# The own term of the attention scores as four diagonal products on TensorE

## The chip, the core and the metric

One core of a Trainium2 chip runs the whole layer as one program. The metric is device time in microseconds from the start to the end of one execution. TensorE does the matrix products, VectorE and ScalarE the work between them, GpSimd part of the elementwise work on data in SBUF, and DMA queues bring weights and store the result.

## What is computed

A layer of two parts over 8 sequences of 256 tokens with 256 features, in FP32: x + attention(layernorm(x)), and then x + feed-forward(layernorm(x)) with weights that are packed in 4 bits. The change lies in the attention, 16 heads of 128 rows each. Its core is a scan with two decaying states:

```python
def step(carry, xs):
    Sk, Sv = carry
    q_t, k_t, v_t, w_t, g_t, b_t = xs
    gt = jnp.exp(g_t)
    bw = b_t[:, :, None] * w_t
    Sk = Sk * gt[:, :, None, :] + k_t[..., :, None] * bw[:, :, None, :]
    Sv = Sv * gt[..., None] + bw[..., None] * v_t[:, :, None, :]
    s = jnp.einsum('bhd,bhdm->bhm', q_t, Sk) * SCALE
    a = jax.nn.softmax(s, axis=-1)
    o_t = jnp.einsum('bhm,bhmd->bhd', a, Sv)
    return ((Sk, Sv), o_t)
```

The scores s of a token have a term of each earlier token, weighed by the decay between the two, and a term of the token itself without decay: its own q times its own k, times its row of w. This last one is the own term.

## The kernel before, in words

A tile is two sequences of one head, 512 tokens as four chunks of 128 columns. There are 16 heads x 4 tiles = 64 steps. The scan isn't run token by token: decays and sources are doubled over eight levels (level 0 pairs neighbours, level 7 joins the two halves of a sequence), and each level gives one pair of score products and one pair of mix products.

The steps are pipelined. In one step four tiles are under way: a (projections, convolutions, its own q k products), b (scores, levels 0 to 7), c (softmax done, its mixes, levels 0 to 7) and d (output). The order of the work on each engine is written out by hand in a function `step` for each engine, and semaphores tie the engines together; every engine runs its queue in that order. The loop's body holds four steps, one for each tile of a head, so an engine passes the loop's branch once in four steps.

What the change and the prediction speak of, in the order of a step:

- TensorE's `step` begins with tile c: it transposes the finished scores sT into the PSUM bank `sbk` (L984), when VectorE's last addition into sT is done (`add_done`). Then come four products that finish the output of tile d (L989 to L992), projections (L923, L918), low-rank products (L999, L1034), column sums (L1008, L1009), the transposes of the exponentials e into `sbk` again (L1015), the output projection (L1025), and the loop over levels: a score product (L955, level 7 L960), the turn of the next level (L940) and a mix product (L974). The Q projection stands behind the mix of level 1; it waits for VectorE's taps of W. Behind the mix of level 6 stand the own products of tile a (L1062, q times k for each chunk, into `sbk`). L1075 and L1076 end the step.
- VectorE, in the loop over levels, multiplies the score product (L577, level 0 L572), adds it to sT (L586), and copies the mix product under a mask (L598). Between them stand the convolution taps (L561). Behind level 7, for tile b, it waits for the transposes and forms the scores: four operations (L674), one for each chunk, w_tok times the diagonal number alpha plus the bank. Then the maximum (L678) and its negative (L680). Then og (L686) and den_eps (L689) of tile c. Then, for tile a, it draws alpha out of a_own (L698, four multiplications by the identity with a sum along the row) and merges two pieces of a_own under a mask (L703). The merge leaves the diagonal as it was. Early in the next step stand the taps of V (L561), ms (L614) and the products prods of e with w_tok (L624).
- ScalarE copies `sbk` to a_own with the scale rho (L847) late in a step, squares the outputs (L868), and takes the exponential of the scores with the negative maximum as bias (L875).
- GpSimd cuts a_own into the masked pieces a_lev (L489) once the merge is done, grows the levels (L478, L481), and weighs the transposed exponentials for each level (L498, `weigh`), behind rho (L527, L532) for levels 6 and 7.

Of the kernel before, what the change touches and what calls it, by code (L numbers as in the profile page):

```python
# [192 lines left out]
def attention(nc, sem, norm, args):  # L193
# [5 lines left out]
    with ctx:  # L199
# [3 lines left out]
        def bank(name):  # L203
# [42 lines left out]
        a_next = sb("a_next", [P, 2, NS, P])  # L246
        alpha = sb("alpha", [P, 2, NC])
        a_lev = sb("a_lev", [P, 7, NS, P])
# [3 lines left out]
        sT = sb("sT", [P, TT])  # L252
        scores = sb("scores", [P, NC, P])
        top = sb("top", [P, NC])
# [46 lines left out]
        x_full, x_read, zero_done, add_done = sem("x_full"), sem("x_read"), sem("zero_done"), sem("add_done")  # L301
        alpha_ready, scores_ready, own_mix_ready, diag_done = (
            sem(n) for n in ("alpha_ready", "scores_ready", "own_mix_ready", "diag_done"))
        s_full, top_ready, negtop_ready, exp_done = sem("s_full"), sem("top_ready"), sem("negtop_ready"), sem("exp_done")
# [63 lines left out]
        with nc.Block() as block:  # L368
# [172 lines left out]
            def _(dve):  # L541
# [4 lines left out]
                def step(dve, a, b, c, d):  # L546
# [70 lines left out]
                    if c is not None:  # L617

                        at_least(dve, exp_done, c.times(1, 1))
                        at_least(dve, tok_read, c.times(1, 1))  # L620
                        at_least(dve, alpha_ready, c.times(1, 1))
                        at_least(dve, diag_done, c.times(1))
# [28 lines left out]
                    for k in range(LV):  # L651
                        if b is not None:
                            score(k)
                            if k >= 2:
                                add(k - 1)
                            if k == LV - 1:
                                add(k)
                        if c is not None:
                            mix(k)
                        if k == 3 and a is not None:  # L660
                            at_least(dve, wss_ready, a.times(1, 1))
                            at_least(dve, rho1_ready, a.times(1))
                            dve.tensor_scalar(rho0[:, :], wss[:, :], 1e-6, None, ALU.add).then_inc(rho0_ready, 1)
                        for n, back in taps_after.get(k, ()):
                            if back == 1 and a is not None and a.u == 0:
                                dve.wait_ge(taps_in[n], a.times(4, 16))
                            tap_back(a, n, back)
                    if b is not None:

                        at_least(dve, s_full, b.times(1, 1))  # L670
                        at_least(dve, alpha_ready, b.times(1, 1))
                        at_least(dve, exp_done, b.times(1))
                        for ch in range(NC):
                            last = dve.scalar_tensor_tensor(scores[:, ch, :], w_tok[:, b.u % 2, ch, :], alpha[:, b.u % 2, ch:ch + 1],  # L674
                                                            sbk[:, ch * P:(ch + 1) * P], ALU.mult, ALU.add)
                        last.then_inc(scores_ready, 1)
                        at_least(dve, scores_ready, b.times(1, 1))
                        dve.tensor_reduce(top[:, :], scores[:, :, :], AX.X, ALU.max).then_inc(top_ready, 1)  # L678
                        at_least(dve, top_ready, b.times(1, 1))
                        dve.tensor_scalar(neg_top[:, :], top[:, :], -SCALE, None, ALU.mult).then_inc(negtop_ready, 1)  # L680
# [11 lines left out]
                    if a is not None:  # L692

                        at_least(dve, own_mix_ready, b.times(1) if b is not None else 0)
                        at_least(dve, scores_ready, a.times(1, -1))
                        at_least(dve, own_read, a.times(1, 1))
                        for ch in range(NC):
                            last = dve.scalar_tensor_tensor(prods[:, ch, :], a_own[:, ch, :], 1.0, ident[:, :],  # L698
                                                            ALU.mult, ALU.mult, accum_out=alpha[:, a.u % 2, ch:ch + 1])
                        last.then_inc(alpha_ready, 1)  # L700
                        at_least(dve, alpha_ready, a.times(1, 1))
                        dve.sem_inc(mix_seen, 1)
# [6 lines left out]
            def _(act):  # L709
# [18 lines left out]
                def step(act, a, b, c, d):  # L728
# [112 lines left out]
                    if a is not None:  # L841
                        at_least(act, rho_ready, a.times(1, 1))
                        at_least(act, own_full, a.times(1, 1))
                        at_least(act, cut_done, a.times(2))
                        at_least(act, alpha_ready, a.times(1))
                        for ch in range(NC):
# [22 lines left out]
                    if b is not None:  # L869
# [4 lines left out]
                        for ch in range(NC):  # L874
                            last = act.activation(e[:, ch, :], scores[:, ch, :], ACT.Exp,  # L875
                                                  bias=neg_top[:, ch:ch + 1], scale=SCALE,
# [6 lines left out]
            def _(pe):  # L883
# [24 lines left out]
                def step(pe, a, b, c, d):  # L908
# [69 lines left out]
                    if c is not None:  # L978

                        at_least(pe, add_done, c.times(LV - 1, LV - 1))  # L980
                        at_least(pe, own_read, c.upto(2))
                        at_least(pe, et_read, c.times(1))
                        for ch in range(NC):
                            last = pe.transpose(sbk[:, cols(ch)], sT[:, cols(ch)], ident[:, :])  # L984
                        last.then_inc(s_full, 1)
# [356 lines left out]
```

## Time and profile before

| what | value |
|---|---|
| median of 3 runs | 2535.86 us (2532.87 to 2536.3) |
| the profiled execution, its own time | 2533.48 us |
| its span, first to last instruction | 2532.0 us |
| mean granted clock of TensorE | 0.977 of full speed |
| TensorE busy | 2161.7 us, 85% of the span, 11776 instructions |
| VectorE busy | 1852.2 us, 73%, 4684 instructions |
| ScalarE busy | 1655.8 us, 65% |
| GpSimd busy | 1446.0 us, 57% |
| DMA | 22.38 MB, mean 9 GB/s |

The attention takes the first 2100 us or so of the span, the feed-forward part the rest. No engine is busy all the time and the DMA queues hardly at all, so the shares say little here: in a pipeline of this kind what matters is, at each place of a step, which engine the others wait for. The timelines of one step show that.

### The profile page before, as it was taken

The page shows a single profiled execution, that of the slowest core. Times are in us where ns is not written, and L with a number is a line of the kernel's source. Part 1 is how long each engine was busy: PE and PEld are TensorE (multiplying, and loading weights), DVE is VectorE, ACT ScalarE, POOL GpSimd, SP SyncE. Part 2 cuts the span into 40 slices and gives each one's busy share as a digit, 9 for nine tenths or more (in the row PEclk, how much of TensorE's full clock was granted, in tenths as well). Part 3 has the DMA queues.
Part 4 walks back from the last instruction along what each step waited for, and adds up shares of the span by engine and source line. Part 5 has one row for each costly group of instructions (what it writes and reads, how often), then busy time and mean ns, then how long its engine had stood idle before and what let it go on. Part 6 is the DMA issues. An engine that isn't in the chain of part 4 may idle for free. (4 is left out here: it accounts for less than half of the span.)

```text
span 2532.0 us, 48447 instructions
## 1 busy us (share of the span) xinstructions
PE 2161.7 (85%) x11776; PEld 1596.5 (63%) x11776; DVE 1852.2 (73%) x4684; ACT 1655.8 (65%) x3946; POOL 1446.0 (57%) x1780
## 2 busy tenths in 40 slices
PE   6788888888888888888888888888888884889999
PEld 4566666666666666666666666666666663455555
DVE  3688888888888888888888888888888885641111
ACT  3777777777777777777777777777777761331111
POOL 3566666666676767676666666666666662210000
PEclk8899999999999999999999999999999995899999
DMA  1000000000000000000000000000000002000000
GB/s 51 1 11 4 11 4 10 4 10 4 10 4 10 4 10 4 10 4 10 4 10 4 10 4 10 4 10 4 10 4 10 4 1 53 1 0 9 8 8 8
DMA packets 46927, 22.38 MB, mean 9 GB/s; under 512 B 18305, under 2 KB 45441, under 8 KB 46721
## 3 DMA queue, kind: packets, MB, share of 16 engines
q1 hardware_dynamic: 46720, 20.55, 3.0%
q14 instruction: 190, 1.55, 0.2%
q8 instruction: 17, 0.28, 0.0%
HBM read 18.44 MB, written 2.10 MB: 8 GB/s over the span
## 5 line engine op out<-in xcount | busy, mean ns | idle before, releaser
L561 DVE SCALAR_TENSOR_TENSOR conv<-pj,taps,conv 128x510 f32<-128x510 f32 (+2 forms) x768 | 577.3, 752 | 79.2 <-ACT conv L756 64.5
L478 POOL TENSOR_TENSOR scan<-halves,scan 128x256 f32<-128x256 f32 x448 | 333.2, 744 | 408.7 <-ACT halves L746 408.6
L955 PE MATMUL xb<-a_lev,lT 128*128 128x128 f32 x1792 | 302.1, 291 | 169.3 <-issue 121.3
L955 PEld LDWEIGHTS xb<-a_lev,lT 128*128 128x128 f32 x1792 | 241.2, 192 | 293.7 <-issue 152.6
L923 PE MATMUL pj<-normT,w_in 128*128 128x512 f32 x768 | 371.9, 607 | 41.3 <-DVE conv L561 39.5
L489 POOL TENSOR_TENSOR a_lev<-a_own,masks 128x768 f32<-128x768 f32 (+1 forms) x128 | 264.7, 2089 | 227.9 <-DVE a_own L703 227.9
L498 POOL TENSOR_TENSOR eP<-eT,halves 128x256 f32<-128x256 f32 x448 | 348.9, 785 | 0.0
L974 PE MATMUL xb<-eP,halves 128*128 128x128 f32 x1792 | 294.4, 287 | 46.1 <-POOL eP L498 27.6
L481 POOL TENSOR_TENSOR scan<-halves 128x256 f32<-128x256 f32 x448 | 311.1, 694 | 0.0
L746 ACT ACTIVATE halves<-scan 128x512 f32<-128x512 f32 x448 | 298.4, 666 | 1.4 <-POOL scan L481 1.4
L598 DVE COPY_PREDICATED mix_own<-masks,xb 128x256 f32<-128x256 uint32 x448 | 271.0, 605 | 24.7 <-PE xb L974 22.5
L974 PEld LDWEIGHTS xb<-eP,halves 128*128 128x128 f32 x1792 | 237.3, 193 | 80.4 <-DVE mix_own L598 51.4
L756 ACT ACTIVATE conv<-pj,taps 128x512 f32<-128x512 f32 x256 | 173.5, 683 | 159.7 <-PE pj L923 95.1
L577 DVE TENSOR_TENSOR part<-xb,halves 128x256 f32<-128x256 f32 x384 | 160.4, 418 | 92.6 <-PE xb L955 75.4
L1223 DVE TENSOR_TENSOR inter<-gelu,ffn 128x512 f32<-128x512 f32 x64 | 44.0, 687 | 250.3 <-PE ffn L1310 250.3
L923 PEld LDWEIGHTS pj<-normT,w_in 128*128 128x128 f32 x768 | 131.8, 191 | 150.6 <-issue 100.2
L586 DVE TENSOR_TENSOR sT<-sT,part 128x256 f32<-128x256 f32 x448 | 217.5, 486 | 6.6
L777 ACT ACTIVATE lT<-lb 128x256 f32<-128x256 f32 x512 | 193.8, 378 | 40.6 <-PE lb L940 27.5
L1263 ACT ACTIVATE gelu<-ffn 128x512 f32<-128x512 f32 x64 | 38.1, 595 | 243.4 <-PE ffn L1302 243.3
L940 PE MATMUL lb<-ident,halves 128*128 128x128 f32 x896 | 172.6, 274 | 1.4 <-DVE ms L615 0.7
L732 ACT ACT_TABLE_LOAD x128 | 164.2, 1283 | 2.2
L847 ACT ACTIVATE a_own<-sbk,rho 128x128 f32<-128x128 f32 x256 | 73.2, 369 | 108.0 <-PE sbk L1062 108.0
(147 smaller groups left out, 4552.5 us busy)
## 6 DMA issues: line engine op xcount, KB each, us to landing
w_in<-in_L_attn_Ww SPq DMA_DIRECT2D x16, 128.0 KB, 2.2
w_in<-in_L_attn_Wk SPq DMA_DIRECT2D x16, 128.0 KB, 2.2
w_in<-in_L_attn_Wq SPq DMA_DIRECT2D x16, 128.0 KB, 2.2
w_in<-in_L_attn_Wv SPq DMA_DIRECT2D x16, 128.0 KB, 2.2
wo_raw<-in_L_attn_Wo SPq DMA_DIRECT2D x16, 128.0 KB, 2.0
out<-resid SPq DMA_DIRECT2D x4, 512.0 KB, 2.9
resid<-in_L_attn_hidden_states SPq DMA_DIRECT2D x1, 1536.0 KB, 8.2
wf<-in_L_attn_Wf SPq DMA_DIRECT2D x16, 64.0 KB, 1.9
```

The costliest lines, as they stand in the source:

```text
L478: pool.tensor_tensor(walk(line, 0, (2 * h, P // h), (TT + h, 2), (1, h)), packed(half(i, k)[:, 0:SEQ], k), walk(line, h, (2 * h, P // h), ...
L481: pool.tensor_tensor(walk(line, SEQ, (2 * h, P // h), (TT + h, 2), (1, h)), packed(half(i, k)[:, SEQ:TT], k), walk(half(i, k), 2 * h - 1, ...
L489: pool.tensor_tensor(walk(a_lev[:, low], 0, (NS * P, n), (1, NS * P)), walk(a_own[:, 2], 0, (0, n), (1, NS * P)), walk(masks[:, low, 0], 0 ...
L498: pool.tensor_tensor(packed(eP[:, k, :], k), picked(eT[:, :], k), right(c, k), ALU.mult).then_inc(ep_done, 1)
L561: dve.scalar_tensor_tensor(dst, src, taps[:, n, KW - 1 - back:KW - back], dst, ALU.mult, ALU.add).then_inc(conv_done, 1)
L586: dve.tensor_tensor(picked(sT[:, :], k), picked(sT[:, :], k), packed(part[:, k % 2, :], k), ALU.add).then_inc(add_done, 1)
L598: dve.copy_predicated(picked(mix_own[:, :, :].rearrange("p c q -> p (c q)"), k), mask_all(k).bitcast(U32), packed(xb[1][:, 0:SEQ], k)).the ...
L746: act.activation(packed(half(i, k), k), moved(i, k), ACT.Copy).then_inc(keep_done, 1)
L777: act.activation(lT[:, k % 3].rearrange("p c m -> p (c m)"), lb[:, 0:NS * P], ACT.Copy).then_inc(lev_read, 1)
L923: last = pe.matmul(pj[n % 2][:, :], w_in[:, n, k, :], normT[:, k, cols(a.u, TT)], start=(k == 0), stop=(k == KT - 1))
L955: last = pe.matmul(xb[0][:, cols(n)], lT[:, k % 3, n, :], a_lev[:, k, n, :], start=True, stop=True)
L974: last = pe.matmul(xb[1][:, cols(n)], left(c, k, n if k < 7 else 1 - n), eP[:, k, cols(n)], start=True, stop=True)
```

## The change

The own term moves from VectorE to TensorE. VectorE makes own_diag, the four chunks of a_own with all but their diagonals set to zero, by one multiplication with the identity behind level 5 of tile b. TensorE multiplies own_diag with w_tok, four products into `sbk`, and then adds the scores to it by four products of sT with the identity into the same bank, in place of the transposes. The maximum and the exponential read the bank. The operations that drew out alpha and formed the scores are gone, with their tensors and semaphores.

```diff
-        alpha = sb("alpha", [P, 2, NC])
+        own_diag = sb("own_diag", [P, NC, P])
-        scores = sb("scores", [P, NC, P])
...
+                        if k == 5 and b is not None:
+
+                            at_least(dve, merged, b.times(1, 1))
+                            at_least(dve, s_full, b.times(1))
+                            dve.tensor_tensor(own_diag[:, :, :], a_own[:, :, :], ident_all(), ALU.mult
+                                              ).then_inc(own_diag_ready, 1)
...
                         at_least(dve, s_full, b.times(1, 1))
-                        at_least(dve, alpha_ready, b.times(1, 1))
+                        dve.tensor_reduce(top[:, :], sbk[:, :].rearrange("p (c m) -> p c m", c=NC), AX.X, ALU.max
+                                          ).then_inc(top_ready, 1)
+                        at_least(dve, top_ready, b.times(1, 1))
                         at_least(dve, exp_done, b.times(1))
-                        for ch in range(NC):
-                            last = dve.scalar_tensor_tensor(scores[:, ch, :], w_tok[:, b.u % 2, ch, :], alpha[:, b.u % 2, ch:ch + 1],
-                                                            sbk[:, ch * P:(ch + 1) * P], ALU.mult, ALU.add)
-                        last.then_inc(scores_ready, 1)
-                        at_least(dve, scores_ready, b.times(1, 1))
-                        dve.tensor_reduce(top[:, :], scores[:, :, :], AX.X, ALU.max).then_inc(top_ready, 1)
-                        at_least(dve, top_ready, b.times(1, 1))
...
-                        for ch in range(NC):
-                            last = dve.scalar_tensor_tensor(prods[:, ch, :], a_own[:, ch, :], 1.0, ident[:, :],
-                                                            ALU.mult, ALU.mult, accum_out=alpha[:, a.u % 2, ch:ch + 1])
-                        last.then_inc(alpha_ready, 1)
-                        at_least(dve, alpha_ready, a.times(1, 1))
...
-                            last = act.activation(e[:, ch, :], scores[:, ch, :], ACT.Exp,
+                            last = act.activation(e[:, ch, :], sbk[:, ch * P:(ch + 1) * P], ACT.Exp,
...
-                        at_least(pe, add_done, c.times(LV - 1, LV - 1))
+                        at_least(pe, own_diag_ready, c.times(1, 1))
+                        at_least(pe, tok_read, c.times(1, 1))
                         at_least(pe, own_read, c.upto(2))
                         at_least(pe, et_read, c.times(1))
                         for ch in range(NC):
-                            last = pe.transpose(sbk[:, cols(ch)], sT[:, cols(ch)], ident[:, :])
+                            pe.matmul(sbk[:, cols(ch)], own_diag[:, ch, :], w_tok[:, c.u % 2, ch, :], start=(ch == 0), stop=False)
+                        at_least(pe, add_done, c.times(LV - 1, LV - 1))
+                        for ch in range(NC):
+                            last = pe.matmul(sbk[:, cols(ch)], sT[:, cols(ch)], ident[:, :], start=False, stop=(ch == NC - 1))
                         last.then_inc(s_full, 1)
```

How it moves instructions, at three places. The line numbers of the changed kernel are a few lower than those of the kernel before. Each row is one instruction as the program has it; an FP32 product here is two records in the trace, a transpose one.

TensorE, between the last mix of one step and the output products of the next, before:

```order
L974 MATMUL xb<-eP,scan 128x128 [waits ep_done,mix_read]
L974 MATMUL xb<-eP,scan 128x128
L1075 MATMUL ob<-mix_own,v_rho 128x128 [waits og_done,vt_read,mix_read]
L1076 MATMUL ob<-mix_own,v_rho 128x128
L984 MATMUL sbk<-ident,sT 128x128 [waits et_read,own_read,add_done]
L984 MATMUL sbk<-ident,sT 128x128 x3
L989 MATMUL ob<-mix_own,v_rho 128x128 [waits mix_read]
```

and now:

```order
L966 MATMUL xb<-eP,scan 128x128 [waits ep_done,mix_read]
L966 MATMUL xb<-eP,scan 128x128
L1071 MATMUL ob<-mix_own,v_rho 128x128 [waits og_done,vt_read,mix_read]
L1072 MATMUL ob<-mix_own,v_rho 128x128
L977 MATMUL sbk<-w_tok,own_diag 128x128 [waits own_read,et_read,tok_read,own_diag_ready]
L977 MATMUL sbk<-w_tok,own_diag 128x128 x3
L980 MATMUL sbk<-ident,sT 128x128 [waits add_done]
L980 MATMUL sbk<-ident,sT 128x128 x3
L985 MATMUL ob<-mix_own,v_rho 128x128 [waits mix_read]
```

The four own products stand ahead of the wait for VectorE's last addition, and the transposes have become products behind it.

VectorE, from level 5 to the first operation of level 6, before:

```order
L577 TENSOR_TENSOR part<-xb,halves 128x256 [waits add_done,keep_done]
L586 TENSOR_TENSOR sT<-sT,part 128x8x2x16 [waits add_done,x_read]
L598 COPY_PREDICATED mix_own<-masks,xb 128x4x2x32 [waits mix_full,mix_read]
L53 REGISTER_ALU
L53 REGISTER_ALU [waits x_full]
L577 TENSOR_TENSOR part<-xb,halves 128x256 [waits add_done,keep_done]
```

and now:

```order
L576 TENSOR_TENSOR part<-xb,halves 128x256 [waits add_done,keep_done]
L585 TENSOR_TENSOR sT<-sT,part 128x8x2x16 [waits add_done,x_read]
L597 COPY_PREDICATED mix_own<-masks,xb 128x4x2x32 [waits mix_full,mix_read]
L666 TENSOR_TENSOR own_diag<-a_own,ident 128x512 [waits s_full,merged]
L53 REGISTER_ALU
L53 REGISTER_ALU [waits x_full]
L576 TENSOR_TENSOR part<-xb,halves 128x256 [waits add_done,keep_done]
```

One multiplication has come in between the mix copy of level 5 and the score operation of level 6.

VectorE, from the end of the levels to the end of the step, before:

```order
L674 SCALAR_TENSOR_TENSOR scores<-w_tok,alpha,sbk 128x128 [waits exp_done,alpha_ready,s_full]
L674 SCALAR_TENSOR_TENSOR scores<-w_tok,alpha,sbk 128x128 x3
L678 TENSOR_REDUCE top<-scores 128x4 [waits scores_ready]
L680 TENSOR_SCALAR neg_top<-top 128x4 [waits top_ready]
L686 TENSOR_TENSOR og<-ob,gate 128x512 [waits y_full,gate_read,osq_done]
L689 SCALAR_TENSOR_TENSOR den_eps<-den 128x4 [waits ms_ready,exp_done]
L698 SCALAR_TENSOR_TENSOR prods,alpha<-a_own,ident 128x128 [waits own_read,scores_ready,own_mix_ready]
L698 SCALAR_TENSOR_TENSOR prods,alpha<-a_own,ident 128x128 x3
L703 COPY_PREDICATED a_own<-below,a_own 128x256 [waits alpha_ready]
```

and now:

```order
L675 TENSOR_REDUCE top<-sbk 128x4 [waits s_full]
L679 TENSOR_SCALAR neg_top<-top 128x4 [waits exp_done,top_ready]
L685 TENSOR_TENSOR og<-ob,gate 128x512 [waits y_full,gate_read,osq_done]
L688 SCALAR_TENSOR_TENSOR den_eps<-den 128x4 [waits ms_ready,exp_done]
L695 COPY_PREDICATED a_own<-below,a_own 128x256 [waits own_read]
```

Eight operations are gone, and the merge waits for ScalarE's copy of a_own alone.

## Rows read from the trace of the kernel before

**Rows 1.** Timeline of TensorE (start us, duration us, engine, line, operation, [idle before <- releaser]).
```profile
1043.06 0.65 PE L984 MATMUL sbk<-ident,sT 128*128 128x128 f32 x4 [0.66 <-DVE sT L586]
...
1056.82 0.71 PE L955 MATMUL xb<-a_lev,lT 128*128 128x128 f32 x4 [0.82 <-DVE resid L643]
...
1075.30 0.39 PE L1076 MATMUL ob<-mix_own,v_rho 128*128 128x128 f32 x2
...
1076.17 0.66 PE L984 MATMUL sbk<-ident,sT 128*128 128x128 f32 x4 [0.48 <-DVE sT L586]
...
1076.66 0.39 PE L989 MATMUL ob<-mix_own,v_rho 128*128 128x128 f32 x2
...
1088.89 0.66 PE L974 MATMUL xb<-eP,halves 128*128 128x128 f32 x4
...
1092.45 1.99 PE L923 MATMUL pj<-normT,w_in 128*128 128x512 f32 x4 [0.58 <-DVE conv L561]
...
1103.55 0.68 PE L974 MATMUL xb<-eP,halves 128*128 128x128 f32 x4 [0.44 <-POOL eP L498]
...
1104.07 1.06 PE L1062 MATMUL sbk<-qT,kT 128*128 128x128 f32 x8
...
1104.96 0.61 PE L1067 MATMUL fb<-qT,kT 128*128 128x128 f32 x4
...
1107.40 0.66 PE L984 MATMUL sbk<-ident,sT 128*128 128x128 f32 x4 [0.49 <-DVE sT L586]
```

**Rows 2.** Timeline of VectorE, the same three steps.
```profile
1045.74 0.69 DVE L686 TENSOR_TENSOR og<-ob,gate 128x512 f32<-128x512 f32 x1
...
1047.50 0.45 DVE L703 COPY_PREDICATED a_own<-below,a_own 128x256 f32<-128x256 uint32 x1 [0.15 <-DVE prods L698]
...
1050.72 1.53 DVE L561 SCALAR_TENSOR_TENSOR conv<-pj,taps,conv 128x510 f32<-128x510 f32 x2 [2.78 <-ACT conv L756]
...
1053.59 0.89 DVE L624 SCALAR_TENSOR_TENSOR prods<-e,w_tok 128x128 f32<-128x128 f32 x1
...
1071.04 0.44 DVE L598 COPY_PREDICATED mix_own<-masks,xb 128x256 f32<-128x256 uint32 x1
...
1076.86 1.12 DVE L674 SCALAR_TENSOR_TENSOR scores<-w_tok,alpha,sbk 128x128 f32<-128x128 f32 x4 [0.41 <-PE sbk L984]
...
1084.17 1.35 DVE L624 SCALAR_TENSOR_TENSOR prods<-e,w_tok 128x128 f32<-128x128 f32 x1
...
1089.81 1.30 DVE L598 COPY_PREDICATED mix_own<-masks,xb 128x256 f32<-128x256 uint32 x1
...
1095.77 0.44 DVE L598 COPY_PREDICATED mix_own<-masks,xb 128x256 f32<-128x256 uint32 x1
...
1096.10 1.51 DVE L561 SCALAR_TENSOR_TENSOR conv<-pj,taps,conv 128x508 f32<-128x508 f32 x2
...
1102.36 0.45 DVE L598 COPY_PREDICATED mix_own<-masks,xb 128x256 f32<-128x256 uint32 x1
...
1103.43 0.94 DVE L586 TENSOR_TENSOR sT<-sT,part 128x256 f32<-128x256 f32 x1
```

**Rows 3.** Timeline of ScalarE, the square of the outputs in the ordinary step.
```profile
1077.75 0.60 ACT L868 ACTIVATE o_sq<-ob 128x512 f32<-128x512 f32 x1
```

**Rows 4.** Timeline of GpSimd, the end of both steps and one tie.
```profile
1053.54 0.80 POOL L498 TENSOR_TENSOR eP<-eT,halves 128x256 f32<-128x256 f32 x1
...
1071.36 0.20 POOL L532 TENSOR_TENSOR rho<-rho,beta 128x4 f32<-128x4 f32 x1 [0.35 <-POOL rho L527]
...
1071.51 0.73 POOL L498 TENSOR_TENSOR eP<-eT,halves 128x256 f32<-128x256 f32 x1
...
1102.68 0.73 POOL L498 TENSOR_TENSOR eP<-eT,halves 128x256 f32<-128x256 f32 x1
...
1103.36 0.73 POOL L498 TENSOR_TENSOR eP<-eT,scan 128x256 f32<-128x256 f32 x1
```

**Rows 5.** Waits (engine, what waited, releaser: us in total, times, longest us).
```profile
PEld sbk L984 <- issue: 12.7, 15, 0.8
```

More of the change, by code:

```diff
@@ L301, in attention @@
         x_full, x_read, zero_done, add_done = sem("x_full"), sem("x_read"), sem("zero_done"), sem("add_done")
-        alpha_ready, scores_ready, own_mix_ready, diag_done = (
-            sem(n) for n in ("alpha_ready", "scores_ready", "own_mix_ready", "diag_done"))
+        own_diag_ready, own_mix_ready, diag_done = (
+            sem(n) for n in ("own_diag_ready", "own_mix_ready", "diag_done"))
         s_full, top_ready, negtop_ready, exp_done = sem("s_full"), sem("top_ready"), sem("negtop_ready"), sem("exp_done")
@@ L620, in step @@
                         at_least(dve, tok_read, c.times(1, 1))
-                        at_least(dve, alpha_ready, c.times(1, 1))
                         at_least(dve, diag_done, c.times(1))
@@ L692, in step @@
                     if a is not None:
-                        at_least(dve, own_mix_ready, b.times(1) if b is not None else 0)
-                        at_least(dve, scores_ready, a.times(1, -1))
                         at_least(dve, own_read, a.times(1, 1))
-                        for ch in range(NC):
-                            last = dve.scalar_tensor_tensor(prods[:, ch, :], a_own[:, ch, :], 1.0, ident[:, :],
-                                                            ALU.mult, ALU.mult, accum_out=alpha[:, a.u % 2, ch:ch + 1])
-                        last.then_inc(alpha_ready, 1)
-                        at_least(dve, alpha_ready, a.times(1, 1))
                         dve.sem_inc(mix_seen, 1)
@@ L844, in step @@
                         at_least(act, cut_done, a.times(2))
-                        at_least(act, alpha_ready, a.times(1))
+                        at_least(act, own_diag_ready, a.times(1))
                         for ch in range(NC):
```

## The prediction

> **What bounds the kernel now.** I read the page first, for where the time lies, then the timelines of TensorE, VectorE, ScalarE and GpSimd over one iteration of the attention loop, then the waits. The loop runs 15 iterations of four steps; one step scores one tile of 512 tokens. The iteration repeats with hardly any spread, so I work with one ordinary step (TensorE's L984 at 1076.17 to the next L984 at 1107.40, 31.23 us) and with the step behind the loop's branch (1043.06 to 1076.17, 33.11 us) [rows 1]. Of the four steps of an iteration three are ordinary.
>
> In the ordinary step the reader is to see three stretches.
>
> First, from L984 on TensorE runs without a wait to the first mix product (L974, 1088.89). VectorE takes that product at 1089.81, 0.92 us later [rows 1, 2]. Where VectorE is known to be waiting, it starts 0.69 us after the first of four passes (L984 at 1076.17, scores at 1076.86). So TensorE is ahead of VectorE here by only 0.92 - 0.69 = 0.23 us. **This 0.23 is all the room that TensorE has.** Behind it VectorE's convolution taps release the Q projection (L923, 1092.45, waited 0.58 for VectorE) [rows 1].
>
> Second, the projection starts two chains. On one, VectorE's score and mix operations alternate with TensorE. The other goes over ScalarE and GpSimd and ends with the weighing for level 6 (1102.68), for which TensorE's mix product at 1103.55 waited 0.44 us [rows 1, 4].
>
> Third, from there TensorE runs on until L1076, whose two passes start at 1075.30 in the row before our step. It then stands until VectorE's last addition lets L984 go [rows 1].
>
> **TensorE's new work.** Four FP32 products of 128x128 are eight records: L1062 starts at 1104.07 and the line behind it at 1104.96, so 0.89 us, 0.111 us a pass. The four transposes of L984 are four records, 0.49 us to the start of L989 [rows 1]. The change turns the transposes into ordinary products with the identity, so eight passes in place of four, and puts eight passes for the own term ahead of them. Their operands are ready: own_diag is made at level 5, and the copy of a_own that they wait for lies ahead of the last mix. So they start when L1076's two passes are over, at 1075.30 + 0.22 = 1075.52. Eight passes end at 1076.41 and the next eight at 1077.30. L989 started at 1076.66, so all that follows on TensorE comes 0.64 us later. Of the added 12 x 0.111 = 1.33 us, 0.69 us falls into the old wait.
>
> The Trainium skill (TensorE: Matmul & The Clock Gate, section Terms) calls the transpose mode four times faster for FP32, which speaks against giving it up. The rows show a factor of two, by counts of records of equal pitch; the four would be the last rival below.
>
> **VectorE's savings.** It loses the four score operations (1.12 us at L674) and the four that draw out the diagonal, with the wait behind them: from og at 1045.74 to the merge at 1047.50 are 1.76 us, of which og takes 0.69, so about 1.07 us goes [rows 2]. It gains one 128x512 multiplication. I cost it at 0.69 us, what og takes at that size [rows 2]. The maximum and ScalarE's exponential now read a PSUM bank. No row shows either in that form, so I bound each between 0 and 0.1 us, either sign, and take 0. The cover is the square of the outputs (0.60 us), which starts 1.09 us behind L989 and is delayed by TensorE's 0.64 us: it now ends at 1077.75 + 0.64 + 0.60 = 1078.99, later than the maximum that starts near 1077.4, and sets when the exponential starts [rows 1, 3]. If that is late by 0.1 us, VectorE's taps behind it are, inside VectorE's own gain. The merge comes earlier and with it GpSimd's masks. VectorE's stretched product at L624 (1.35 us) loses its stretch [rows 2]. All this brings VectorE earlier to the first mix, and there it meets TensorE 0.64 us later. VectorE's gain ends in a wait.
>
> **Ordinary step:** 0.64 - 0.23 = +0.41 us, at the first mix, and both chains behind the projection move with it.
>
> **Step behind the branch.** TensorE's first instruction there is held by its own sequencer, 15 times, 0.8 us each [rows 5], so the own products can't use the wait: they start near 1043.06, and all sixteen passes end at 1044.84, 1.29 us later than the transposes did. The square then runs from 1045.93 to 1046.53 and og follows at 1046.58. The merge, without the diagonal's four operations, comes at 1046.58 + 0.69 = 1047.27 in place of 1047.50. VectorE then waits 2.78 us across the branch [rows 2]; I take that as fixed, so the taps start 0.23 us earlier. VectorE sets the pace of this step (TensorE waited 0.82 us for it at 1056.82 [rows 1]), so the step gains 0.23 us, less what own_diag costs.
>
> **own_diag at level 5.** VectorE starts an instruction about 0.34 us after a mix copy of this size (1095.77 to 1096.10 [rows 2]). So own_diag is ready at 1102.36 + 0.34 = 1102.70 in the ordinary step, where GpSimd's weighing has begun at 1102.68 [rows 2, 4]. Two such operations don't run together: the addition at 1103.43, 0.07 us behind a weighing at 1103.36, took 0.94 us and ended after it [rows 2, 4]. In the tie at 1053.54 and 1053.59, with GpSimd 0.05 us ahead, VectorE again lost (0.89 us). So I take own_diag to wait for the weighing, run to about 1104.1, and stay inside VectorE's idle time before level 7: cost 0. If it goes first, the weighing is 0.69 us late, and TensorE's product with it, since TensorE waits there already.
>
> The Trainium skill (SBUF — State Buffer, section Who interferes with whom) says that the order of issue decides and the second one blocks for the whole instruction. The two stretched operations agree; the rule puts 1102.68 ahead of 1102.70.
>
> Behind the branch the order differs. own_diag is ready at 1071.04 + 0.34 = 1071.38, with only the short rho operation (1071.36, 0.20 us) ahead and the weighing at 1071.51 behind [rows 2, 4]. There own_diag goes first and ends near 1072.07; the weighing starts 0.54 us late, on the path: +0.54 us.
>
> **Sum.** An iteration: 3 x 0.41 - 0.23 + 0.54 = +1.54 us. Fifteen are 23.1 us, three ordinary steps ahead of the loop 1.2 us: +24 us on the profiled execution's 2533.48 us, **2558 us**. That execution lies 2.4 us under the median of the runs shown, 2535.86. The feed-forward part is untouched.
>
> **Rivals.**
>
> *own_diag first everywhere.* For it: the lead is 0.02 us, and the nearest tie in rows has 0.05. Against: both ties went to whoever began first. Price: 48 ordinary steps x 0.69 = 33 us more, 2591 us. It decides in one place, the weighing of level 6.
>
> *Faster: VectorE's relief rules.* If the sixteen passes fitted into the old wait and the old transposes' time (0.65 + 0.49 = 1.14 us, 0.071 us a pass in place of 0.111), TensorE would keep its place and VectorE's relief would count at the first mix: 0.23 us in each ordinary step, and the 1.07 us of an earlier merge behind the branch. An iteration gains 3 x 0.23 + 1.07 = 1.76 us, all 26 us: 2507 us. For it speaks VectorE's long unbroken run and the 1.35 us product; against it the pitch of every FP32 product in the rows.
>
> *No change.* If products with the identity kept four passes, TensorE's shift would be 0.20 us, under the 0.23, and the ordinary steps would stay; behind the branch the merge would come 0.23 + 0.44 = 0.67 us earlier, against 0.54 for own_diag. Within 2 us of now: 2532 us.
>
> *Four passes more per product.* Sixteen passes for the turned term make the shift 1.53 us, an ordinary step +1.30, the step behind the branch +0.64 + 0.54: 5.1 us an iteration, 2613 us. Nothing in the rows speaks for it. The factor of the Trainium skill (TensorE: Matmul & The Clock Gate, section Terms) would be this case.
>
> **How the numbers follow.** Forecast 0.60, own_diag first 0.22, no change 0.09, faster 0.06, the last 0.03. The forecast's own range is 2548 us (no collision behind the branch, 8 us less, and 2 us for the readers of PSUM) to 2568 (one ordinary step in three loses the tie, 11 us). Its upper rival adds 2591, so the range is 2546 to 2592, with most of the two cases in it. A measurement here tells 0.2%, 5 us, from no change. Faster 0.06, same 0.09, slower 0.85.
>
> **What would show it.** Right: eight records for the own term and eight for the turned states per step; the first starting with L1076's end; L989's line about 0.64 us later against VectorE's last addition; VectorE idle before the first score or mix; own_diag stretched to about 1.4 us in three steps of four, with TensorE's level-6 mix product where it was. Wrong: VectorE still unbroken up to the first mix; a pitch under 0.1 us; the weighing of level 6 stretched in ordinary steps, which is the first rival; or a new wait of ScalarE's exponential.

## The result and the profile after

The changed kernel takes **2643.63 us** in the median (2634.59 to 2667.56) beside 2535.06 us of the kernel before on the same chip: ratio 1.0433, 95% interval 1.0404 to 1.0462. The forecast was 2558 us, 2546 to 2592. The sign was right, the size not, by a factor of four: the profiled executions differ by 2634.59 - 2533.48 = 101 us, where the sum gave 24.

The timeline of TensorE in the changed kernel, at an ordinary step's start and at the branch (start us, duration us, engine, line, operation, [idle before <- releaser]):

```profile
1059.00 0.39 PE L1072 MATMUL ob<-mix_own,v_rho 128*128 128x128 f32 x2
1059.22 1.06 PE L977 MATMUL sbk<-w_tok,own_diag 128*128 128x128 f32 x8
1060.12 1.06 PE L980 MATMUL sbk<-ident,sT 128*128 128x128 f32 x8
1061.01 0.39 PE L985 MATMUL ob<-mix_own,v_rho 128*128 128x128 f32 x2
...
1090.83 0.39 PE L1072 MATMUL ob<-mix_own,v_rho 128*128 128x128 f32 x2
1094.06 1.15 PE L977 MATMUL sbk<-w_tok,own_diag 128*128 128x128 f32 x8 [2.84 <-issue]
1095.05 0.61 PE L980 MATMUL sbk<-ident,sT 128*128 128x128 f32 x4
1096.67 0.71 PE L980 MATMUL sbk<-ident,sT 128*128 128x128 f32 x4 [1.01 <-issue]
1097.21 0.39 PE L985 MATMUL ob<-mix_own,v_rho 128*128 128x128 f32 x2
```

The ordinary step is as forecast: eight passes (L977) when L1072's two are over, eight more (L980), and L985 2.01 us behind L1072, where its counterpart L989 stood 1.36 us behind L1076 [rows 1]: 0.65 us later. At the branch (the jump from the loop's end back to its head) TensorE waits twice, 2.84 and 1.01 us, with all operands ready. The releaser is "issue": nothing that the profile shows holds the engine, so the wait is put down to its own sequencer, the part that brings its instructions.

Some of its waits (line, releaser: us in total, times, longest us; PEld is the weight load):

```profile
PEld sbk L977 <- issue: 39.9, 15, 3.1
...
PEld xb L966 <- POOL eP L497: 19.4, 15, 1.3
...
PEld sbk L980 <- issue: 10.4, 12, 1.4
```

[Rows 5] showed 12.7 us of issue waits there, at most 0.8 us each; now they are 39.9 + 10.4 us. The page's DMA queues (packets, MB, share) show what the sequencer may be waiting for, instructions on queue q8:

```profile
q8 instruction: 144, 2.36, 0.4%
q14 instruction: 188, 1.54, 0.2%
```

The page of the kernel before has, with q14 at 190:

```profile
q8 instruction: 17, 0.28, 0.0%
```

A transfer on q8 is 16.4 KB (2.36 MB / 144). TensorE's program of before is some 4500 instructions by my count, so 17 transfers carry it once, with some 260 instructions to a transfer; such a transfer's worth of code is called a piece here. Now q8 carries about nine pieces more at each of the loop's 14 taken branches.

Where the time lies, by step. The table is worked out from the timelines: means over 13 iterations, from one turn of the state scores to the next, in us; the last column is the time below full clock in an iteration (step x (1 - granted clock), from the windows).

```
run                 ordinary  into branch  behind it  ordinary  iteration  below full clock
before                 31.22        31.47      32.94     31.24     126.86        0.0
after                  31.76        35.09      34.49     31.85     133.18        2.0
after, shifted         31.80        31.68      33.83     32.31     129.61        1.7
  own_diag later       32.10        31.89      32.39     32.11     128.49        0.0
before, shifted        31.21        34.58      36.05     31.22     133.05        3.4
before, all flat       31.06        31.07      31.36     31.04     124.54        0.3
  turned products      31.55        31.57      31.73     31.54     126.38        0.1
after, all flat        31.63        31.65      31.82     31.76     126.86        0.3
  own_diag later       32.04        32.01      32.32     32.07     128.45        0.3
  no TensorE work      31.07        31.10      31.10     31.20     124.47        0.1
```

An iteration grew by 6.32 us where the forecast had 1.54: ordinary steps +0.54 and +0.61 (forecast +0.41), the step into the branch +3.62 (+0.41), the one behind it +1.55 (+0.31). So the miss lies at the branch. "Shifted" and the other runs are told below; "no TensorE work" means that TensorE's part of the change is left out.

### The profile page after: what moved, and what is told of

It reads as the page before. It is cut to its first block and busy times, and to the rows that moved or that the text cites. A ratio compares the mean times of both kernels' runs of the same rounds, so it can differ in the third digit from the quotient of the medians.

```text
span 2633.1 us, 49279 instructions
## 1 busy us (share of the span) xinstructions
PE 2261.6 (86%) x12544; PEld 1712.9 (65%) x12544; DVE 1756.4 (67%) x3980; ACT 1641.9 (62%) x3946; POOL 1482.0 (56%) x1780
## 3 DMA queue, kind: packets, MB, share of 16 engines
q8 instruction: 144, 2.36, 0.4%
q14 instruction: 188, 1.54, 0.2%
## 5 line engine op out<-in xcount | busy, mean ns | idle before, releaser
L497 POOL TENSOR_TENSOR eP<-eT,halves 128x256 f32<-128x256 f32 x448 | 334.8, 754 | 0.3 <-ACT eT L778 0.2
L480 POOL TENSOR_TENSOR scan<-halves 128x256 f32<-128x256 f32 x448 | 329.6, 736 | 0.0
L585 DVE TENSOR_TENSOR sT<-sT,part 128x256 f32<-128x256 f32 x448 | 208.3, 465 | 6.6
```

The lines of the kernel that those rows point to most:

```text
L480: pool.tensor_tensor(walk(line, SEQ, (2 * h, P // h), (TT + h, 2), (1, h)), packed(half(i, k)[:, SEQ:TT], k), walk(half(i, k), 2 * h - 1, ...
L497: pool.tensor_tensor(packed(eP[:, k, :], k), picked(eT[:, :], k), right(c, k), ALU.mult).then_inc(ep_done, 1)
L585: dve.tensor_tensor(picked(sT[:, :], k), picked(sT[:, :], k), packed(part[:, k % 2, :], k), ALU.add).then_inc(add_done, 1)
```

## The experiments

Theory 1: TensorE's loop has become too long to stay on the chip and is fetched again at each branch. Theory 2: the added passes and their waits meet the branch badly themselves. Of each run the time is the median beside the kernel before on the same chip (2535.7 to 2536.0 us).

**The loop moved, not changed** (e1_after_shifted)

```diff
+                for _ in range(300):
+                    pe.wait_ge(const_ready, 1)
                 norm.tensor(pe, [pj[0], pj[1]], low_products)
```

> The changed kernel with 300 satisfied waits (150 instructions) put once at the head of TensorE's program, ahead of its loop; the loop itself is the same, instruction for instruction, and only its place in the program is 150 instructions later. Theory 1 (the loop's code): TensorE's code comes in pieces of 16.4 KB (2.36 MB in 144 transfers on queue q8), some 256 instructions each; counted so from the program's start, the loop lies over 7 pieces in the kernel before (4.46 to 10.55) and over 8 in the changed one (4.65 to 11.13), and 8 don't stay on the chip through an iteration. Shifted it lies at 5.24 to 11.72, over 7 pieces again: q8 falls from 144 to about 20 transfers, the issue waits at L977 and L980 at the branch go back to about 0.8 us each, and the time falls by some 65 to 80 us, to 2555 to 2575. Theory 2 (the twelve added passes and their waits themselves meet the branch badly): the loop's instructions are the same, so q8 may do as it likes, the waits at the branch stay at 2.8 to 3.1 us and the time stays within 10 us of 2635.

2580.49 us, 63 us less than the changed kernel, though 150 instructions longer. Queues and waits:

```profile
q8 instruction: 19, 0.31, 0.1%
...
PEld sbk L979 <- issue: 0.2, 1, 0.2
```

Nothing but the place of the loop in the program was changed, and the waits are gone, so Theory 2 falls. Length alone doesn't decide either: the loop is as long as before the shift. The time missed the range by 5 us: the waits cost 9 us at the start (the first L982 at 104.05 us, in the changed kernel at 95.0), and something else is left behind the branch, below.

**The loop longer, no passes added** (e2_before_pad70, e3_before_pad150)

```diff
                     def mix(k):
...
+                        if not isinstance(c.g, int):
+                            for _ in range(5):
+                                pe.wait_ge(const_ready, 1)
```

with 10 in place of 5 in the second.

> The kernel before with 160 satisfied waits in each iteration of TensorE's loop (40 a step, five ahead of each mix product; the compiler packs them two to an instruction, 70 more instructions, loop at 4.46 to 10.82 pieces: still 7). No pass is added and nothing else is changed. Theory 1: q8 stays at about 17 to 18 transfers, the branch keeps its 0.8 us, and the time grows only by what the waits themselves cost on the path, 0 to 25 us. Theory 2: the same, since no pass is added. If any longer loop were enough (no step at the eighth piece), q8 would rise here too, and the time by 30 to 40 us beyond that.

> The same with 320 satisfied waits an iteration (160 more instructions, loop at 4.46 to 11.17 pieces: 8). Theory 1: q8 jumps to about 140 transfers, the first instruction of an iteration (L984) shows an issue wait near 3 us in place of 0.8 us, the steps on both sides of the branch grow by 2 to 3 us each, and the time is 60 to 80 us above the kernel with half as many waits, besides the waits' own cost (as much again as the first half cost). Theory 2: only the waits' own cost, twice that of the first half; q8 stays near 17.

2578.77 and 2576.31 us; q8 117 and 144 transfers; the issue wait at the loop's head 48.0 us and 36.9 us. Both refetch, so the first missed its expectation: 70 instructions are enough. The count of where the loop lies in pieces was off. If the pieces begin 46 to 71 instructions earlier than I count, all loops that stayed (before, shifted after) lie over seven pieces and all that were refetched over eight. Twice the padding did not cost more.

**The unchanged loop moved onto an eighth piece** (e13_before_shifted64): the first diff with `range(128)`, on the kernel before.

> The kernel before, nothing changed but 128 satisfied waits (64 instructions) once at the head of TensorE's program, ahead of its loop. By the runs so far the pieces begin 46 to 71 instructions earlier than counted from the program's start (70 more instructions at the loop's end made it refetch, a loop that starts 150 later than the changed one's did not), so the loop of before, counted at 4.71 to 10.80 after the shift, should lie over 8 pieces instead of 7. Theory 1: q8 rises from 17 to about 117 transfers, TensorE's first instruction of an iteration waits 3 us or more for its own sequencer, the steps on both sides of the branch grow by 2 to 3 us in all, and the time is 2570 to 2595 with no work changed (4 us of it the waits themselves). Rival (the added work of the change, not the place of the code): 2535 to 2541.

2600.56 us, ratio 1.0244 (1.0222 to 1.0265), 5 us above the range:

```profile
q8 instruction: 135, 2.21, 0.4%
...
PEld sbk L986 <- issue: 53.4, 15, 4.3
...
PEld ob L991 <- issue: 29.1, 13, 2.6
```

No work is changed, and the time grows by 65 us. With e1, which takes the waits away by a shift, this settles the cause of the branch's cost: the place of TensorE's loop in its program. That its iteration (133.05 us) is as long as the changed kernel's (133.18) is chance: it has 3.4 us below full clock where the changed kernel has 2.0, while its ordinary steps are the shorter ones. The seven and eight pieces are a count that fits all runs, not a thing that a trace shows. Why the transfers are 7 to 9 a branch stays open.

**TensorE's loop written out flat** (e4_after_flat_pe)

```diff
-                run(step)(pe)
+                def flat(eng):
+                    for n in range(NT + 3):
+                        step(eng, *(Tile(0, n - lag) if 0 <= n - lag < NT else None for lag in range(4)))
+
+                flat(pe)
```

> The changed kernel with TensorE's loop written out flat (67 steps one behind the other, no branch); the other engines keep their loops. The work and its order are the same. Theory 1: no branch, so no refetch at one: the issue waits at L977 and L980 go, q8 carries the whole program once (some 26000 instructions, 100 transfers or so, ahead of need), and the time is 2545 to 2565, the kernel before plus the ordinary steps' 25 us and less the 0.8 us that each branch cost TensorE before. Theory 2: the passes cost the 5 us behind the other engines' branches all the same: 2620 to 2640.

2572.32 us, above Theory 1's range by 7 us and far from Theory 2's: q8 carries the program once (102 transfers), and of the issue waits at the old branches one of 0.5 us is left. What is left behind the branch is the same as in e1.

**What was left: own_diag and the clock.** In e1 the step behind the branch is 32.5 us in three iterations of thirteen and 34.0 to 34.5 in ten. A long one, TensorE's timeline:

```profile
1745.65 0.38 PE L934 MATMUL lb<-ident,scan 128*128 128x128 f32 x2
1747.08 1.03 PE L968 MATMUL xb<-eP,halves 128*128 128x128 f32 x4 [1.05 <-POOL eP L497]
1747.91 1.91 PE L1060 MATMUL sbk<-qT,kT 128*128 128x128 f32 x8
```

and the windows (us; busy time and count of PE, PEld, DVE, ACT and POOL; then PEclk, DMA share, GB/s):

```profile
1746.00:1747.00 1.00, 0.03 (x1) 0.00 (x0) 1.00 (x3) 0.39 (x1) 1.00 (x3) 1.00 0.00 0
1747.00:1748.00 1.00, 0.92 (x5) 0.92 (x6) 0.31 (x1) 0.00 (x0) 1.00 (x3) 0.66 0.00 0
1748.00:1749.00 1.00, 1.00 (x7) 1.00 (x7) 0.45 (x1) 0.00 (x0) 1.00 (x2) 0.50 0.00 0
1749.00:1750.00 1.00, 1.00 (x6) 1.00 (x6) 0.00 (x0) 0.09 (x1) 0.29 (x1) 0.50 0.00 0
```

TensorE stands while it waits 1.05 us for the weighing behind own_diag; then the granted clock is 0.50, 1.2 GHz, and eight passes take 1.91 us in place of 1.06. The ordinary steps of e1 are not all spared: three of the last column's thirteen are 33.9 to 34.2 us long, with the clock down, where own_diag went ahead of the weighing (on this tie see below). The test moves own_diag (e6_shifted_diag_late):

```diff
-                        if k == 5 and b is not None:
+                        if k == 6 and b is not None:
```

> The shifted kernel (e1_after_shifted, 2580 us) with own_diag made one level later on VectorE, behind the level-6 copy in place of the level-5 copy; same work, same lengths of code. In e1 the step behind the branch is 32.5 us where TensorE keeps its granted clock of 1.00 and 34.0 to 34.5 us where the clock falls to 0.50 near the level-6 mix product, just after a wait of 1.05 us for GpSimd's last-but-one weighing, which own_diag (0.68 us, ahead of it there) holds back. Theory 1a (own_diag's place makes that wait, and the wait lets the clock fall): the weighing comes 0.5 to 0.7 us earlier, the clock stays at 1.00 in all steps, the step behind the branch is 31.9 to 32.5 us everywhere, and the time falls by 22 to 32 us to 2548 to 2560. Theory 1b (the clock falls for the longer step as such, wherever own_diag stands): the same share of steps at 34 us, time within 8 us of 2580. If the later own_diag holds up the own products instead, the wait at L979 shows own_diag as its releaser and the ordinary steps grow.

2572.09 us. The clock is at 1.00 in all 52 steps of the middle, the step behind the branch 32.39 us everywhere, as theory 1a said, and the wait is that of the kernel before again (PEld xb L974 there: 11.3 us, 15 times; in e1 19.3):

```profile
PEld xb L968 <- POOL eP L497: 11.3, 15, 1.0
```

But the ordinary steps grew by 0.3 us, so the time fell by 8 us and not by 22, and missed the range. The expectation's last sentence had this case, and the waits show its place:

```profile
ACT a_own L839 <- DVE own_diag L666: 130.1, 61, 2.3
...
PEld sbk L979 <- issue: 16.8, 62, 0.4
```

By the program ScalarE copies the next tile's a_own only when own_diag has read the old one, and TensorE's own products wait for that copy. In an ordinary step of e6 they start 0.25 us behind the copy's end and 0.50 us behind L1074's start; in e1 the copy waits for TensorE's L1060 instead, ends 0.39 us ahead of them, and the 0.50 is 0.23. These 0.27 us are most of the 0.35 us by which such a step grew (31.75 to 32.10).

**The price of the passes** (e7_shifted_no_own)

```diff
-                        for ch in range(NC):
-                            pe.matmul(sbk[:, cols(ch)], own_diag[:, ch, :], w_tok[:, c.u % 2, ch, :], start=(ch == 0), stop=False)
...
-                            last = pe.matmul(sbk[:, cols(ch)], sT[:, cols(ch)], ident[:, :], start=False, stop=(ch == NC - 1))
+                            last = pe.matmul(sbk[:, cols(ch)], sT[:, cols(ch)], ident[:, :], start=(ch == 0), stop=(ch == NC - 1))
```

> The shifted kernel without its sixteen added own-term passes a step on TensorE's eight-pass pattern: the four own products are left out (the own term is missing from the scores), the turned state scores remain products, own_diag is still made and waited for. Loop at 5.12 to 11.35 pieces, so no refetch either way. It prices the own products on the ordinary step, 31.75 us with them and 31.23 us in the kernel before. Theory (TensorE's place in the step sets it, shift 0.64 us less a slack): without them TensorE's first products come 0.4 us or more earlier and the ordinary step falls to 31.2 to 31.35 us, 0.4 to 0.5 less, and the time by about 0.45 x 60 = 27 us to some 2550. Rival (VectorE's rearranged neighbours set the 0.52 us: the fourth weighing product and the own mix now stretched to 0.88 and 1.03 us): the ordinary step stays within 0.15 us of 31.75.

2578.27 us, ordinary step 31.67 where the clock holds: the rival's number. The edit takes away eight passes a step, not the sixteen of the expectation, and the expectation was badly worked out: without the own products the state products still wait for sT, so TensorE wins only about 0.2 us. It tells nothing between the two; the next runs do. The time hardly falls also because own_diag went ahead of the weighing in 12 of 47 steps that aren't behind the branch, and the clock fell in eight of these.

**No branch at all** (e8_before_flat_all, e9_after_flat_all_late, e12_after_flat_all): the flat loop above for TensorE, VectorE, ScalarE and GpSimd; in e9 own_diag is one level later.

> The kernel before with the step loop of TensorE, VectorE, ScalarE and GpSimd written out flat; no branch is left in the 67 steps. In the kernel before the step behind the branch is 32.92 us and the one into it 31.47 us against 31.23 us in the others; q14 carries 190 transfers there (13 an iteration), which I read as the other engines' code fetched again. If the branches make these 1.9 us an iteration, all steps come to 31.2 us and the time falls by 15 x 1.9 = 29 us to about 2507 (2500 to 2515). If they come from the new head's work itself (its weights, its taps), it stays within 6 us of 2535. If flat code (some 100 TensorE transfers and as many for the others) can't be fetched ahead of need, new issue waits show and it is slower, 2550 or more.

> The changed kernel with all four engines' step loops written out flat and own_diag one level later: no branch, no refetch at one. By the theories together the steps are all ordinary ones of 31.6 to 31.75 us, so 60 x 0.45 = 27 us above the flat kernel before: 2525 to 2545. If it comes out below the flat kernel before, the own term on TensorE pays once the branch is gone, and the forecast's sum for the ordinary step was wrong in sign.

> The changed kernel as it is, own_diag at level 5, with all four engines' loops flat: what the change costs with no branch and no refetch at one. Theory A with the steps measured behind loops: 31.05 + 0.52 = 31.55 us an ordinary step, 2501 + 62 x 0.5 = 2528 to 2540, 15 to 27 us below the flat kernel with own_diag one level later (2555). If own_diag at level 5 lets the granted clock fall in flat code as it did behind the branch, steps of 33 to 34 us show and it is up to 25 us more.

Measured: 2501.43 us (ratio 0.9867, 0.985 to 0.9883), 2555.06 and 2531.46 us (0.9981, 0.9972 to 0.9991). The flat kernel before beats both kernels. The change costs 30 us there. e9 missed its range by 10 us; beside e12 the later own_diag costs it some 0.4 us an ordinary step, with the same wait of ScalarE's copy (125.2 us) as in e6.

**One part alone, in flat code**: is it TensorE's later place (Theory A of the expectations) or VectorE's new order of work (Theory B) that makes the ordinary step longer? (e11_flat_turned_products: VectorE as before; e10_flat_relief_alone: VectorE as changed)

```diff
-                            last = pe.transpose(sbk[:, cols(ch)], sT[:, cols(ch)], ident[:, :])
+                            last = pe.matmul(sbk[:, cols(ch)], sT[:, cols(ch)], ident[:, :], start=(ch == 0), stop=(ch == NC - 1))
```

is e11; e10 is e12 without the own products and with the transposes back.

> The flat kernel before (2501 us, ordinary steps 31.05 us) with one edit on TensorE: the four transposes of the state scores become products with the identity, four passes more, VectorE unchanged. Theory A: the four added passes behind the wait for sT are 0.47 us (0.96 us to the next product in place of 0.49 us) and pass through to the step: ordinary step 31.4 to 31.55 us, time 2501 + 62 x 0.4 = 2522 to 2532. Theory B: within 0.15 us of 31.05, 2498 to 2510.

> The changed kernel, all four engines' loops flat, with the four own products left out and the turned state scores back to transposes: VectorE has the changed program (eight operations fewer, own_diag more), TensorE the one of before. The own term is missing from the scores. The flat kernel before has ordinary steps of 31.05 us and 2501 us. Theory A (TensorE's later place behind the state scores makes the 0.52 us): the ordinary step is 31.05 us or less, 2485 to 2505. Theory B (VectorE's rearranged neighbours make it): 31.3 us or more, 2515 and above.

2531.98 and 2495.41 us. The ordinary steps are 31.55 and 31.07 beside 31.06: the turned products alone make 0.49 of the whole change's 0.57 us, VectorE's relief gives the ordinary step nothing, and the own products with own_diag make the small rest. Theory A holds.

## Why the prediction missed, by its own steps

**The step that failed: "TensorE's first instruction there is held by its own sequencer, 15 times, 0.8 us each", carried over unchanged.** The row was read as a property of the branch. Two things in it are wrong.

The size depends on where TensorE's loop lies, and the change adds 101 instructions to the loop (1558 in an iteration before, 1659 after), which the forecast put at nothing. Where the loop lies over seven pieces the changed kernel has no such wait (e1: 0.2 us in all); over eight it waits 2.5 to 3.1 us at L977 and up to 1.4 us more at L980, and the unchanged kernel waits up to 4.3 us (e13). No rival had it; q8's 17 transfers against 14 branches, which tell that nothing was fetched twice, stood on the page of before and went unread. The Trainium skill (Runtime: NRT & Kernel Launch, section Instruction fetch mechanics) says that a taken branch whose target isn't in the current two-page window forces a fetch before execution goes on. The stall agrees with the runs; the window of two pages does not, since a TensorE loop over seven pieces stayed. The 128 KiB that the same section gives TensorE are, by its figures, eight blocks of 256 instructions, an estimate nearer to what the runs show.

And even before the change the 0.8 us were not a wait that the own products could not use. At the branch of [rows 1] the weight load waits for issue, and VectorE's last addition ends within that wait:

```profile
1043.05 0.42 PEld L984 LDWEIGHTS sbk<-ident,sT 128*128 128x128 f32 x4 [0.84 <-issue]
...
1041.89 0.94 DVE L586 TENSOR_TENSOR sT<-sT,part 128x256 f32<-128x256 f32 x2
```

L984 starts 0.23 us behind the end of that addition, and 0.06 us behind it in the ordinary steps: the sequencer cost 0.17 us there, and [rows 1] name VectorE as the product's releaser. In e1 the own products start at the branch as in any step, 0.22 us behind L1074.

**TensorE's shift of 0.64 us: right** (0.65), and so were the counts of passes. That it passes to the step, and that VectorE's gain ends in a wait, is right, by e10 and e11; the wait's place was another, as follows.

**The ordinary step, +0.41: mis-sized, +0.54.** The 0.23 us of room at the first mix was not room. VectorE of the changed kernel in an ordinary step:

```profile
1067.70 0.16 DVE L613 SCALAR_TENSOR_TENSOR ms<-lb,den_eps 128x2 f32<-128x2 f32 x1 [1.46 <-PE lb L1005]
...
1069.15 0.96 DVE L622 SCALAR_TENSOR_TENSOR prods<-e,w_tok 128x128 f32<-128x128 f32 x1
...
1070.15 1.03 DVE L627 TENSOR_TENSOR mix_own<-ident,own_mix 128x512 f32<-128x512 f32 x1
```

It waits for TensorE's column sums ahead of the first mix. It did so before:

```profile
1083.36 0.16 DVE L614 SCALAR_TENSOR_TENSOR ms<-lb,den_eps 128x2 f32<-128x2 f32 x1 [0.62 <-PE lb L1009]
```

That row was not read: VectorE was already TensorE's follower there, and the 0.64 us goes through. Only 0.1 comes back, because the stretched product of 1.35 us did not lose its stretch: it went to the fourth product and to mix_own, 0.96 and 1.03 us in place of 0.28 and 0.69 ([rows 2] show 1.35 for the first).

**own_diag: mostly right in where it waits, wrong in the price.** The tie with the weighing is as close as forecast, and it was decided both ways. Two steps of the changed kernel:

```profile
1055.18 1.24 DVE L666 TENSOR_TENSOR own_diag<-a_own,ident 128x512 f32<-128x512 f32 x1
...
1055.15 0.73 POOL L497 TENSOR_TENSOR eP<-eT,halves 128x256 f32<-128x256 f32 x1
...
888.99 0.69 DVE L666 TENSOR_TENSOR own_diag<-a_own,ident 128x512 f32<-128x512 f32 x1
...
888.97 1.29 POOL L497 TENSOR_TENSOR eP<-eT,halves 128x256 f32<-128x256 f32 x1
```

In 43 of the 47 steps that aren't behind the branch own_diag is stretched to about 1.25 us and TensorE's wait for the weighing stays at 0.43 us or less (0.44 in [rows 1]). In four the weighing is stretched and TensorE waits 1.00 us: the first rival, in one step of twelve. So the rule that whoever begins first wins, taken from two ties of 0.05 and 0.07 us, doesn't hold at 0.02.

Behind the branch own_diag goes first, as forecast, and the delay was sized right: TensorE's wait grew from 0.50 to 1.05 us. But the forecast priced only these 0.54 us, not what the longer stand does to the clock: in e1 ten steps of thirteen, 1.5 to 2 us each (34.0 to 34.5 us against 32.5).

**The step behind the branch itself, +0.31 in sum: not borne out either way.** With the clock at 1.00 and no refetch it is 32.5 us, 0.4 below before. The own products do use the wait there: L1076 starts at 1042.02 in the kernel before, so by the forecast's own terms the sixteen passes end at 1042.02 + 0.22 + 1.78 = 1044.02, 0.82 us earlier than it took, and the step would come to 0.31 - 0.82 = -0.5 us. This is an estimate; no run takes its terms apart.

Of 101 us some 25 are the shift (0.5 us in some 50 steps, an estimate); most of the rest is refetch and the clock. They don't add up singly: with the refetch gone the clock still falls, and with own_diag moved the ordinary steps grow.

## What to carry to other kernels

Count the instructions that a change adds to a loop, and compare the transfers on the engine's instruction queue with the number of taken branches: a loop just short of what stays on the chip can lose 60 us in 2500 by 64 instructions ahead of it, and writing the loop flat gains 34 us here without touching the work. A wait that a profile puts down to the sequencer can hide a wait for another engine: look when the operands were ready before taking it as fixed. Before a slack is taken from one meeting of two engines, look for an earlier row at which the one already waits for the other. A delay on an engine that feeds TensorE is priced with its clock, not by its length alone.

## What was not expected of the hardware

By the count above, with pieces that begin some instructions earlier than counted, TensorE's code stayed on the chip over a loop of seven 16.4 KB pieces and not over eight (17 and 19 transfers against 117 to 144), whichever instructions filled it. A wait of 1.05 us in a busy stretch was followed by a granted clock of 0.50 in most steps, but not in all: in e1 the same 1.05 us at 1489.68 left the next eight passes at 1.06 us. In flat code the clock still fell in one or two of 52 steps. Where GpSimd's weighing began 0.014 to 0.026 us ahead of own_diag, now the one and now the other was stretched (changed kernel and e1); with a lead of 0.12 to 0.17 us, as in nearly all steps of e12, the weighing kept its 0.73 us.
